# A LayerNorm pipeline with its strips reordered: broadcast and apply moved behind the next strip's variance

## What was changed

In each strip's iteration, everything behind Exp (the mean-times-rstd multiply, both broadcast matmuls, both copies and the apply) becomes one deferred block. It is emitted in the next strip's iteration, after that strip's variance and ahead of its Ln; the last strip's block is emitted after the loop. Before, only the apply was deferred, and it was emitted at the end of the next strip's iteration. The operations themselves, their sizes and their number are the same.

```diff
                 tvar = b.op("vector", ... v.tensor_sub(s2_sl, s2_sl, r_sl), wait=[tvs])
+                if apply_pending[0] is not None:
+                    apply_pending[0]()
+                    apply_pending[0] = None
                 tln = b.op("scalar", ... AF.Ln, bias=eps, wait=[tvar])
                 trr = b.op("scalar", ... AF.Exp, scale=-0.5, wait=[tln])
-                tmr = b.op("vector", ... mrb_sl = m_sl * rb_sl, wait=[trr, prev_tpr2[par]])
-                tpr1 = b.op("tensor", ... matmul(PR, ones, rb_sl), wait=wpr)
-                e1 = b.op("scalar", ... RB strip <- PR, wait=[tpr1])
-                tpr2 = b.op("tensor", ... matmul(PR2, ones, mrb_sl), wait=[tmr, pr_done[1]])
-                e2 = b.op("scalar", ... MRB strip <- PR2, wait=[tpr2])
-                ...
-                if apply_pending[0] is not None:
-                    apply_pending[0]()
-                def mk_apply(s4=s4, e2=e2):
-                    def run():
-                        (16 vector operations, wait=[e2])
-                apply_pending[0] = mk_apply()
+                def mk_tail(s4=s4, par=par, trr=trr, m_sl=m_sl, rb_sl=rb_sl, mrb_sl=mrb_sl, ones=ones):
+                    def run():
+                        tmr = b.op("vector", ... mrb_sl = m_sl * rb_sl, wait=[trr, prev_tpr2[par]])
+                        tpr1 = b.op("tensor", ... matmul(PR, ones, rb_sl), wait=wpr)
+                        e1 = b.op("scalar", ... RB strip <- PR, wait=[tpr1])
+                        tpr2 = b.op("tensor", ... matmul(PR2, ones, mrb_sl), wait=[tmr, pr_done[1]])
+                        e2 = b.op("scalar", ... MRB strip <- PR2, wait=[tpr2])
+                        ...
+                        (16 vector operations, wait=[e2])
+                apply_pending[0] = mk_tail()
             apply_pending[0]()
```

More of the change, by code:

```diff
@@ L349, in emit_ln @@
                            wait=[tln], sem=None, inc=0)
[L350 to L358, removed]
-                            wait=wpr, sem="T", inc=1)
@@ L360, in emit_ln, with mk_tail @@
[L360 to L366, removed]
+                def mk_tail(s4=s4, par=par, trr=trr, m_sl=m_sl,
+                            rb_sl=rb_sl, mrb_sl=mrb_sl, ones=ones):
+                    def run():
+                        tmr = b.op("vector", lambda v: v.tensor_tensor(
+                            mrb_sl, m_sl, rb_sl, ALU.mult),
+                            wait=[trr, prev_tpr2[par]], sem=None, inc=0)
+                        wpr = [trr] + ([pr_done[0]] if pr_done[0] else [])
+                        tpr1 = b.op("tensor", lambda t: t.matmul(
+                            PR[:], ones, rb_sl, start=True, stop=True),
+                            wait=wpr, sem="T", inc=1)
+                        e1 = b.op("scalar", lambda s: s.activation(
+                            RB[:, s4 * 512:s4 * 512 + 512], PR[:],
+                            AF.Copy), wait=[tpr1], sem=None, inc=0)
+                        tpr2 = b.op("tensor", lambda t: t.matmul(
+                            PR2[:], ones, mrb_sl, start=True, stop=True),
@@ L367, in emit_ln @@
                             wait=[tmr] + ([pr_done[1]] if pr_done[1]
                                           else []), sem="T", inc=1)
[L369 to L376, removed]
@@ L377, in emit_ln @@
-                ln_state["pr_last"][1] = e2
-                ev_toks.append(e2)
-                if apply_pending[0] is not None:
-                    apply_pending[0]()
-                def mk_apply(s4=s4, e2=e2):
-                    def run():
+                        e2 = b.op("scalar", lambda s: s.activation(
+                            MRB[:, s4 * 512:s4 * 512 + 512], PR2[:],
+                            AF.Copy), wait=[tpr2], sem=None, inc=0)
+                        prev_tpr1[par] = tpr1
@@ L384, in run @@
+                        prev_tpr2[par] = tpr2
+                        pr_done[0] = e1
+                        pr_done[1] = e2
+                        ln_state["pr_last"][0] = e1
+                        ln_state["pr_last"][1] = e2
+                        ev_toks.append(e2)
                         tk = None
@@ L387, in run @@
                                        cb * T + s4 * 512 + 512)
-                            b.op("vector", lambda v, sl=sl, s4=s4:
+                            b.op("vector", lambda v, sl=sl:
                                  v.tensor_tensor(
@@ L392, in run @@
                                      ALU.mult), wait=[e2])
-                            tk = b.op("vector", lambda v, sl=sl, s4=s4:
+                            tk = b.op("vector", lambda v, sl=sl:
                                       v.tensor_tensor(
```

## What the kernel has to compute

```python
def _layernorm(x, axis=-1, eps=1e-5):
    m = jnp.mean(x, axis=axis, keepdims=True)
    v = jnp.var(x, axis=axis, keepdims=True)
    return (x - m) / jnp.sqrt(v + eps)

x = x + attn_a(_layernorm(x), Wk, Wv, Wo, gate, freqs)
x = x + ffn(_layernorm(x), weight)
x = x + attn_b(_layernorm(x), Wq, bq, Wk, bk, Wv, bv, Wo, bo)
x = x + ffn(_layernorm(x), weight)
```

## The kernel as it stood

| | |
|---|---|
| time, median of 2 | 1712.22 us (1711.94 to 1712.49) |
| profiled execution: its own time | 1703.64 us |
| its span, slowest core | 1702.1 us (the cores: 1682.1 to 1702.1) |
| TensorE matmul busy | 1020.3 us, 60% |
| VectorE busy | 835.7 us, 49% |
| ScalarE busy | 641.3 us, 38% |
| chain that ended last, by engine | TensorE 47%, VectorE 29%, ScalarE 11%, issue 5%, DMA 5% |
| of it, the apply of LayerNorm (L389, L394) | 3.3% and 3.3% |

### One profiled run, no edit

One profiled execution on the slowest core, in us unless ns is written; L12 is line 12 of the kernel. 1 busy time (PEld: TensorE's weight loads), 2 busy tenths in 40 slices (PEclk: granted clock), 3 DMA queues, 4 the chain that ended last, 5 costly groups with the idle time before them and its releaser, 6 DMA issues.

```text
span 1702.1 us, 16300 instructions; the slowest of 8 cores (1682.1 to 1702.1 us)
## 1 busy us (share of the span) xinstructions
PE 1020.3 (60%) x5088; PEld 430.6 (25%) x5088; DVE 835.7 (49%) x1072; ACT 641.3 (38%) x747; POOL 57.0 (3%) x69
## 2 busy tenths in 40 slices
PE   0444334441320962862687878888788788777458
PEld 0111111110110420320334343434343434233123
DVE  1466898888989346445532232222223232135453
ACT  0535432443221042033056464646464656712400
POOL 1000000000000100000000000000000000010000
PEclk9767667676655985976888787878787888889669
DMA  9002123311001300000401010101010100022024
GB/s 249 0 1 30 17 29 38 37 13 10 3 0 13 31 7 13 26 13 0 38 1 17 3 16 5 15 6 13 7 15 5 19 1 1 1 29 22 0 68 180
DMA packets 73156, 42.03 MB, mean 25 GB/s; under 512 B 67696, under 2 KB 67696, under 8 KB 71024
## 3 DMA queue, kind: packets, MB, share of 16 engines
q0 software_dynamic: 66592, 16.78, 10.8%
q1 hardware_dynamic: 6480, 24.21, 4.3%
HBM read 47.28 MB, written 10.49 MB: 34 GB/s over the span
## 4 chain that ended last, share of the span: by engine, by line
PE 47%; DVE 29%; ACT 11%; issue 5%; DMA 5%; DVEq 1%; SPq 1%; POOL 1%; ACTq 0%; POOLq 0%
PE PC L639 7%; PE PC L707 6%; PE PRB L781 5%; PE POB L882 4%; PE PRB L804 4%; PE PRB L827 4%; PE POB L886 4%; DVE POOLBF L389 3%; DVE LNT L394 3%; ACT POOLBF L262 3%; PE PD L513 2%; PE PC L905 2%; DVE POOLBF L583 2%; DVE POOLBF L577 2%; DVE POOLBF L565 2%
## 5 line engine op out<-in xcount | busy, mean ns | idle before, releaser
L950 ACT ACTIVATE POOLBF<-PC 128x1024 bf16<-128x1024 f32 x128 | 131.1, 1024 | 163.2 <-PE PC L910 79.9
L262 ACT ACTIVATE POOLBF<-LNT 128x2048 bf16<-128x2048 bf16 x32 | 61.1, 1910 | 235.0 <-DVE LNT L256 230.9
L842 DVE CAST POOLBF<-PRB 128x128 bf16<-128x128 f32 x128 | 37.7, 294 | 178.5 <-PE PRB L833 177.1
L882 PE MATMUL POB<-POOLBF 128*65 128x512 bf16 (+1 forms) x320 | 121.3, 383 | 0.4 <-DVE PF L1006 0.4
L886 PE MATMUL POB<-POOLBF 128*65 128x512 bf16 (+1 forms) x320 | 115.9, 377 | 0.0
L950 ACT ACTIVATE POOLBF<-PD 128x1024 bf16<-128x1024 f32 x96 | 98.3, 1024 | 14.4 <-PE POB L886 0.4
L513 PE MATMUL PD<-LNT,WSB 128*128 128x512 bf16 x128 | 39.2, 474 | 93.4 <-ACT POOLBF L521 93.4
L296 PE MATMUL POB<-LNT,ONESB 128*1 128x512 bf16 x128 | 40.0, 469 | 85.5 <-DVE LNT L256 85.5
L639 PE MATMUL PC<-BIG,WSA 128*128 128x512 bf16 x256 | 60.8, 399 | 45.2 <-DVE BIG L595 39.9
L989 PE MATMUL POB<-PF,ONESRB 1*64 1x512 bf16 x64 | 28.5, 446 | 84.6 <-DVE PF L985 55.0
L707 PE MATMUL PC<-LNT,WSA 128*128 128x512 bf16 x256 | 64.0, 412 | 23.8 <-DVE XT L717 16.5
(11 more groups left out here) (155 smaller groups left out, 2061.7 us busy)
## 6 DMA issues: line engine op xcount, KB each, us to landing
XT<-xT SPq DMA_DIRECT2D x8, 1024.0 KB, 17.8
yT<-XT SPq DMA_DIRECT2D x8, 1024.0 KB, 4.5
BIG<-wts POOLq DMA_DIRECT2D x8, 256.0 KB, 7.0
wsgn<-BIG SPq DMA_DIRECT2D x8, 256.0 KB, 2.7
WSA<-wsgn SPq DMA_DIRECT2D x8, 256.0 KB, 3.4
WSB<-wsgn SPq DMA_DIRECT2D x8, 256.0 KB, 3.7
WSA<-wk POOLq DMA_DIRECT2D x4, 256.0 KB, 5.2
WSA<-wv POOLq DMA_DIRECT2D x4, 256.0 KB, 7.5
```

The lines of the kernel that those rows point to most:

```text
L262: tk = b.op("scalar", lambda s, cb=cb: s.activation(SQF[:, cb * T:(cb + 1) * T], LNT[:, cb * T:(cb + 1) * T], AF.Square), wait=[copy_toks[ ...
L882: t.matmul(PO0[0:65, o:o + N], VSB[:, kt * 130:kt * 130 + 65], ep[:, 0:N], start=(kt == 0), stop=(kt == nkt - 1))
L950: return s.activation(ep[:, 0:1024], ps[:, 0:1024], AF.Exp)
```

## Measured

Run time went down by 0.67%.

| | before | after |
|---|---|---|
| time, median | 1712.28 us | 1700.14 us |
| ratio | | 0.9933, interval 0.9916 to 0.995 |
| profiled execution: its own time | 1703.64 us | 1699.14 us |
| its span, slowest core | 1702.1 us | 1697.6 us |
| VectorE busy | 835.7 us | 835.8 us |

The kernel became 0.67% faster, about 11.5 us (0.0067 x 1712), with an interval of 8.6 to 14.4. No engine has less to do; the same work stands in another order.

What follows compares the result with a forecast made beforehand. VectorE was taken to set the pace in the four LayerNorms; 3.1 us net in three of them, zero for the second attention, gave 9 us off 1712: 1703 us, between 1697 and 1711.

Steps and rivals of the forecast that it cites:

- Strip 0's apply 4.7 us earlier: In each LayerNorm, strip 0's apply goes directly behind its broadcast copy, not behind strip 1's statistics: about 4.7 us earlier.
- The waits between the strips: On VectorE, each apply waits for its own broadcast: 0.3 us better each between middle strips, 2.2 us lost before the last.
- Net 3.1 us in each of three LayerNorms: Each LayerNorm ends 4.7 + 0.6 - 2.2 = 3.1 us earlier; three of the four keep it.
- The last broadcast: The last broadcast matmul, which releases the next stage's weight loads, stands behind strip 2's apply, about 4 us later.
- the first two feed-forward groups would just fit ahead of the last apply: In both feed-forward stages the first two matmul groups, 5 us long, have 8 us of slack, so the gain stays.
- a colder TensorE: Risk: later weight loads and first matmul groups unhidden, 4 us each, with a colder TensorE behind them: about 1725 us.
- The second attention counted as zero: The second attention starts on a weight load; 4 us later there uses up its LayerNorm's gain, so zero counted.
- The first attention keeps the gain: The first attention has its weights already loaded, so it keeps its LayerNorm's 3.1 us.

## Looking back

### Why the prediction was right, and which of its terms were not

The prediction was 1703 us within 1697 to 1711, from a sum of 9 us off 1712; measured were 1700.14 us and 11.5 us off (8.6 to 14.4). Below, times inside a LayerNorm count from its first square on ScalarE, and a stretch goes from the first square of one LayerNorm to that of the next (the last one to the end).

**The main cause.** The gain has two parts. The larger: LayerNorm ends earlier, because the first strip's apply no longer stands behind the second strip's statistics, by 3.0, 1.1, 1.2 and 2.3 us in the four LayerNorms (mean of the cores). The smaller: in the feed-forward stages TensorE's first two matmul groups now start later and run into the third with 1.2 us of idle in place of 8.1, so the third group runs at the upper clock: groups three and four take 3.61 us and not 5.26. In the second LayerNorm with its feed-forward the parts are 1.0 and 1.7 us of the 2.7 gained. With nothing but a later weight load added to the kernel before, that stretch went from 133.3 to 131.7 us; with the weight load made early again in the changed kernel, it went from 130.6 back to 132.3 us on all cores. In the last stretch the same two edits moved 1.9 and 2.4 of the 4.0 us. So of the 10.2 us that three stretches gained, some 6 come from the order of the strips and some 4 from the clock.

**Strip 0's apply 4.7 us earlier: right mechanism, oversized.** It moved from 34.05 to 31.1 us after the first square in the second LayerNorm (2.9 us), and by 3.4 us in the third and fourth and 4.3 in the first on core 0. The term took the copy's time from the trace of before as fixed. The copy waits on TensorE for the statistics matmuls of all four strips, and these ended later after the change: in the second LayerNorm the clock rose some 3.7 us later, the statistics ended at 29.3 us in place of 27.5, and the copy at 31.0 where it had ended at 29.3. That is the whole of the missing 1.8 us. It can go the other way too: with the second attention's weights loaded early, this apply came 6.0 us earlier than before in the third LayerNorm (28.0 against 34.0).

**The waits between the strips: right in sign.** Forecast were 0.6 us gained between the first three and 2.2 lost before the last. Measured from apply to apply in the second LayerNorm: 12.38, 12.73 and 10.74 us, against 12.90, 12.55 and 8.54, that is 0.3 gained and 2.2 lost.

**Net 3.1 us in each of three LayerNorms: too much, and missed is what made up for it.** The three whose gain was counted ended 3.0, 1.1 and 2.3 us earlier, 6.4 in place of 9. The last broadcast, and with it the weight load, came 6.1 us later and not 4. The prediction saw that the first two feed-forward groups would just fit ahead of the last apply, and called this only a cost avoided. It overlooked that the fit takes the 8 us pause away, and that 8 matmuls at 0.52 of the clock were there to be saved. It named a colder TensorE as a risk; the later start brought the opposite, 1.6 to 1.7 us in the first feed-forward stage. That the sum of 9 us came so near the measured 11.5 is in part luck: one term too large and one left out.

**The second attention counted as zero: right at its start, open behind it.** Its fourth query eviction came 85.1 us after the first square, before 85.2 (core 0; 84.4 to 87.6 on the cores after the change). LayerNorm ended 1.2 us earlier, and the later weight load took that back: with the load made early, the distance from LayerNorm's end to this eviction fell from 10.3 (mean of the cores) to 8.9 us. Behind it this stage takes between 793 and 825 us on one core or another, also where its code is the same, so two traces can't show a few us. Over many executions the mean of the cores fell by 14.9 us (about 13 to 17), and the other three stretches give 3.5 + 2.7 + 4.0 = 10.2. So the zero is probably some 5 us too low. The two kernels with the changed order and one weight load made early point the same way, though weakly (14.3 and 16.9 us less than before, from five and four executions, give or take 4 to 5). No run here shows where in the stage that comes from, and the slowest core, which is what the time counts, gained only 11.5.

**The first attention keeps the gain: right.** Its stretch lost 3.5 us; with only the first strip's order put back, 1.8 of them returned.

On the clock, the Trainium skill, TensorE: Matmul & The Clock Gate, section "What's actually happening", says that the throttled state is the default and that activity releases it. The traces agree in the direction: 0.52 behind the 8 us pause, 1.00 where the groups follow each other.

### What to carry to other kernels

When a change shifts when TensorE starts, look at the pauses that it opens or closes and not only at what it waits for: a start that is earlier but then stalls on the same eviction gained nothing here, and cost 1.6 to 1.7 us of clock in the first feed-forward stage. When a single stage varies by 20 us from core to core, measure a change of 10 us stretch by stretch, in all cores, between the same two instructions, and take the mean of the cores over many executions where one trace can't tell. And where engines take their work in the order in which it was issued, look for the place where a ready operation stands behind one that isn't: here it was a strip of bulk work behind the next strip's small serial steps, 2.9 to 4.3 us in each LayerNorm.

### What the runs showed of the hardware that was not expected

The clock fell late in a pause, or only behind it. In the changed kernel with the early feed-forward load, the granted clock was 1.00 in the 4.5 us without matmuls and 0.62 in the 3.6 us after them. In the kernel before it was 0.79 over the 8 us pause: 1.00 from 682.7 to 687.0 us, 0.50 from 688.0 us, and still 0.50 when the third group began. A pause of 1.2 us cost nothing (1.00 after it).

The rise of the clock came 3.7 us later where little else differed. In the second LayerNorm the statistics of the squares began 16.5 us after the first square before and 16.7 after the change (core 0), and the clock, by windows of TensorE on that core, rose near 631.3 us before (19.4 us after the first square) and near 633.0 us after (23.1 us):

```profile
631.20:633.50 2.30, 2.30 (x16) 0.99 0.00 0
```
```profile
629.50:632.90 3.40, 3.40 (x12) 0.55 0.00 0
632.90:639.20 6.30, 6.30 (x39) 1.00 0.00 0
```

The first fence is the kernel before, the second the changed one. At the lower level 12 matmuls took 3.40 us; at the upper one 16 took 2.30. Strip 0's apply, which hangs on this, started 34.05 to 34.07 us after the first square on all eight cores before, and 31.13 us after it on seven of eight after the change (31.02 on the last), though the stage began up to 2.2 and 2.7 us apart on them. Whether the 0.3 us have this effect no run here shows. They aren't needed for it: with only the first strip put back, the squares' statistics began at 16.5 us on every core, and ended at 27.4 to 27.8 us on seven and at 29.0 on one. Nor does a run show why the third LayerNorm's first apply came at 28.0 us with the early attention load and at 30.5 in the changed kernel.
